# Routed down product of a mixture of experts in three float32r products, with POOL splitting its weights

**Profiler page.** The page is one execution under the profiler, slowest core; times in us unless marked ns, Lnnn a source line. Parts: engine busy times, 40 slices in busy tenths (PEclk is TensorE's granted clock), DMA queues, the critical chain, the costliest instruction groups (busy, mean ns, idle before and its releaser), DMA issues. The chain is left out here.

```text
span 1775.0 us, 30350 instructions
## 1 busy us (share of the span) xinstructions
PE 1484.0 (84%) x9396; PEld 1175.5 (66%) x9397; DVE 1025.1 (58%) x1565; ACT 615.6 (35%) x1078; POOL 981.5 (55%) x682
## 2 busy tenths in 40 slices
PE   2698888887888888887527998799899998987997
PEld 0466666666666666666416887587787877876886
DVE  4488988788797878789455766121121211212676
ACT  0444444443443444344222232232233322322332
POOL 1465766666565666666430576665665466433664
PEclk7899998898998989899657999899999999998999
DMA  6400010102001010100022354454444444432453
GB/s 209 166 1 1 19 60 13 66 6 71 0 29 48 12 65 12 65 6 24 6 77 72 105 165 133 168 164 142 154 154 154 153 154 142 153 96 89 128 165 105
DMA packets 94615, 157.59 MB, mean 89 GB/s; under 512 B 7512, under 2 KB 72536, under 8 KB 94304
## 3 DMA queue, kind: packets, MB, share of 16 engines
q1 hardware_dynamic: 59872, 99.70, 16.9%
q0 software_dynamic: 11008, 33.57, 5.8%
q10 hardware_dynamic: 23680, 23.60, 4.2%
HBM read 103.85 MB, written 52.99 MB: 88 GB/s over the span
## 5 line engine op out<-in xcount | busy, mean ns | idle before, releaser
L628 POOL TENSOR_TENSOR q_by_head<-qT,blocks 128x1024 f32<-128x1024 f32 x132 | 260.3, 1995 | 105.3 <-DVE qT L699 104.7
L428 PE MATMUL pS<-q_by_head,kT 128*128 128x512 f32 x512 | 247.6, 629 | 16.6 <-DVE kT L691 16.4
L1394 POOL TENSOR_TENSOR w_hi<-raw,nought 128x1024 fp32r<-128x1024 f32 x64 | 121.1, 1892 | 185.8 <-DMA raw<-in_rw 173.5
L1531 DVE TENSOR_TENSOR r_prod<-r_U,r_act_g 128x512 f32<-128x512 f32 x84 | 58.1, 692 | 268.1 <-ACT r_act_g L1493 268.1
L428 PEld LDWEIGHTS pS<-q_by_head,kT 128*128 128x128 f32 x512 | 98.5, 202 | 119.2 <-issue 117.3
L1450 PE MATMUL r_D<-w_down,aT 128*128 x672 | 159.2, 380 | 1.7 <-ACT r_ys L1507 1.7
L1396 POOL TENSOR_TENSOR w_lo<-raw,w_hi 128x1024 fp32r<-128x1024 f32 x64 | 151.6, 2368 | 5.0
L1493 ACT ACTIVATE r_act_g<-r_G 128x512 f32<-128x512 f32 x84 | 50.2, 597 | 248.8 <-PE r_U L87 248.8
L1450 PEld LDWEIGHTS r_D<-w_down,aT 128*128 128x128 f32 x672 | 121.3, 191 | 15.3 <-issue 2.3
L649 POOL TENSOR_SCALAR_AFFINE_SELECT A<-A 128x1536 f32<-128x1536 f32 x64 | 107.2, 1675 | 27.5 <-ACT A L596 27.5
L1009 POOL DMA_INDIRECT slot_rows<-s_to_scale,s_where x64 | 72.6, 1135 | 86.2 <-DVE s_where L1160 68.2
(11 more groups left out here) (209 smaller groups left out, 4091.1 us busy)
## 6 DMA issues: line engine op xcount, KB each, us to landing
raw<-in_rw SPq DMA_DIRECT2D x64, 512.0 KB, 5.5
w_down<-in_rw SPq DMA_DIRECT2D x32, 512.0 KB, 3.7
slot_rows<-X SPq DMA_DIRECT2D x24, 512.0 KB, 6.3
r_rows<-slot_rows ACTq DMA_DIRECT2D x44, 256.0 KB, 3.0
slot_results<-r_ys ACTq DMA_DIRECT2D x42, 256.0 KB, 3.0
X<-in_x SPq DMA_DIRECT2D x8, 1024.0 KB, 12.7
h_rows<-h POOLq DMA_DIRECT2D x32, 256.0 KB, 2.6
s_rows<-h_rows SPq DMA_DIRECT2D x16, 512.0 KB, 4.4
```

The source lines that it names most:

```text
L428: mm = pe.matmul(pS4[:, n, :].rearrange("p (h l) -> p h l", h=4), kT[p % 2][:, c, l], q_by_head[:, c, h:h + 4, l], start=True, stop=True)
L628: ins = pool.tensor_tensor(q_by_head[:, c, :, l], qT[p % 2][:, c, l].rearrange("p (o l) -> p o l", o=1).broadcast_to([P, HC, P]), blocks[: ...
L1394: pool.tensor_tensor(w_hi[:, k, w], raw[k][:, w], nought[:, :].broadcast_to([P, W3]), ALU.add).then_inc(w_lead, 1)
```

**Timings so far.**

- median of 3 runs: 1778.14 us
- the profiled execution: its own time 1774.96 us, span in the profile 1775.0 us
- busy in the span: TensorE, VectorE, ScalarE, POOL: 84%, 58%, 35%, 55%
- 1110 to 1590 us (most of the routed stage), of 480 us: TensorE, VectorE, ScalarE, POOL busy: 440.37, 91.90, 144.19, 271.30 us
- granted TensorE clock there, share of full speed: 0.96
- L1450, the down product: records, mean duration: 672, 380 ns
- L1394, POOL makes a leading part of 128x1024: x64, mean 1892 ns
- L1396, POOL makes a rest of 128x1024: x64, mean 2368 ns
- L649, POOL, one input of 128x1536 (attention stage): x64, mean 1675 ns
- L1531, VectorE multiplies PSUM by SBUF, 128x512: x84, mean 692 ns
- first and last start of L1450: 1134.3 and 1607.3 us

**Reference program.**

```python
topk_ids = jnp.argmax(x @ gate_w, axis=-1)
xs = x * sigmoid(max logit)
order = jnp.argsort(topk_ids)                 # 8192 rows, sorted by expert
g = ragged_dot(xs[order], routed_gate_w, n)   # 256 -> 512, one matrix per expert
u = ragged_dot(xs[order], routed_up_w, n)     # 256 -> 512
d = ragged_dot(silu(g) * u, routed_down_w, n) # 512 -> 256
```

**Patch.** The down product of a tile becomes four `mm3` (12 float32r products of 256 columns) in place of four float32 products. ScalarE's copy of the turned product out of PSUM now writes its float32r leading part, and VectorE gets one more instruction per tile, which subtracts that from PSUM for the rest. POOL makes the leading part by a copy with one input, where it added a broadcast zero before, and splits all three thirds of an expert's weights. The raw down weights land in one buffer of their own, and SP waits for the whole split of expert e-1 before it loads those of expert e; POOL waits for the down products of expert e-2 before it writes their split.

```diff
-    w_hi, w_lo = sb("w_hi", [P, 2, 2 * W3], F32R), sb("w_lo", [P, 2, 2 * W3], F32R)
-    w_down = sb("w_down", [P, 2, W3])
-    nought = sb("nought", [P, 1])
+    raw_down = sb("raw_down", [P, W3])
+    w_hi, w_lo = sb("w_hi", [P, 2, WEL], F32R), sb("w_lo", [P, 2, WEL], F32R)
...
-    aT = [sb(f"aT{n}", [P, IC, P]) for n in range(2)]
+    a_hi = [sb(f"r_a_hi{n}", [P, IC, P], F32R) for n in range(2)]
+    a_lo = [sb(f"r_a_lo{n}", [P, IC, P], F32R) for n in range(2)]
... SP, load(e, k, n)
                 for j in range(2):
                     if not isinstance(e, int):
-                        sp.wait_ge(w_ready, e * 2 + (j - 3))
+                        sp.wait_ge(w_ready, e * 3 + (j - 5))
                     sp.dma_start(raw[k][:, j * W3:(j + 1) * W3], w[:, j * W3:(j + 1) * W3]).then_inc(raw_in[k][j], 16)
-                if not isinstance(e, int):
-                    first_tile = sp.value_load(start_i[0:1, bass.ds(e - 1, 1)], min_val=1, max_val=SLOT_TILES)
-                    sp.wait_ge(s["down_done"], first_tile)
-                sp.dma_start(w_down[:, k, :], w[:, 2 * W3:3 * W3]).then_inc(raw_in[k][2], 16)
+                if not isinstance(e, int) or e:
+                    sp.wait_ge(w_ready, e * 3)
+                sp.dma_start(raw_down[:, :], w[:, 2 * W3:3 * W3]).then_inc(raw_in[k][2], 16)
... POOL, split(e, k, n)
-                for j in range(2):
+                for j in range(3):
                     w = slice(j * W3, (j + 1) * W3)
                     pool.wait_ge(raw_in[k][j], n * 16 + 16)
                     if not isinstance(e, int):
                         if j == 0:
                             pool.wait_ge(s["gu_done"], first_tile)
+                        if j == 2:
+                            pool.wait_ge(s["down_done"], first_tile)
                         apart(pool, noted, e)
-                    pool.tensor_tensor(w_hi[:, k, w], raw[k][:, w], nought[:, :].broadcast_to([P, W3]), ALU.add).then_inc(w_lead, 1)
-                    pool.wait_ge(w_lead, e * 2 + (j + 1))
-                    pool.tensor_tensor(w_lo[:, k, w], raw[k][:, w], w_hi[:, k, w], ALU.subtract).then_inc(w_ready, 1)
-                pool.wait_ge(raw_in[k][2], n * 16 + 16)
-                pool.sem_inc(down_in, 1)
+                    source = raw[k][:, w] if j < 2 else raw_down[:, :]
+                    pool.tensor_copy(w_hi[:, k, w], source).then_inc(w_lead, 1)
+                    pool.wait_ge(w_lead, e * 3 + (j + 1))
+                    pool.tensor_tensor(w_lo[:, k, w], source, w_hi[:, k, w], ALU.subtract).then_inc(w_ready, 1)
... TensorE, down(it, k)
-                pe.wait_ge(down_in, expert + 1)
-                wait(pe, "a_out", through(it, k))
+                pe.wait_ge(w_ready, expert * 3 + 3)
+                wait(pe, "alo", through(it, k))
                 wait(pe, "y_out", through(it, k - 1))
                 for j in range(IC):
-                    mm = pe.matmul(pD[:, 0:E], aT[k % 2][:, j, :], w_down[:, bass.ds(slot, 1), j * E:(j + 1) * E].rearrange("p a w -> p (a w)"),
-                                   start=j == 0, stop=j == IC - 1)
+                    at = 2 * W3 + j * E
+                    mm = mm3(pe, pD[:, 0:E], (a_hi[k % 2][:, j, :], a_lo[k % 2][:, j, :]),
+                             (weights(w_hi, slot, at, E), weights(w_lo, slot, at, E)), j == 0, j == IC - 1)
... ScalarE
-                        act.activation(aT[j % 2][:, :, :], pA[:, :].rearrange("p (j l) -> p j l", j=IC), ACT.Copy).then_inc(s["a_out"], 1)
+                        act.activation(a_hi[j % 2][:, :, :], pA[:, :].rearrange("p (j l) -> p j l", j=IC), ACT.Copy).then_inc(s["ahi"], 1)
... VectorE
+                    if not behind(2):
+                        j = k - 2
+                        wait(dve, "ahi", through(it, j))
+                        dve.tensor_tensor(a_lo[j % 2][:, :, :], pA[:, :].rearrange("p (j l) -> p j l", j=IC),
+                                          a_hi[j % 2][:, :, :], ALU.subtract).then_inc(s["alo"], 1)
```

More of the change, by code:

```diff
@@ L1325, in routed @@
     pA, pD = ps("A"), ps("D")
-    names = "turned xhi xlo gu_done silu_done mul_done aturned a_out down_done y_out"
+    names = "turned xhi xlo gu_done silu_done mul_done aturned ahi alo down_done y_out"
     s = {n: sem(n) for n in names.split()}
@@ L1329, in routed @@
     raw_in = [[sem(f"raw_in{n}{j}") for j in range(3)] for n in range(2)]
-    w_lead, w_ready, down_in, nought_set, noted = sem("w_lead"), sem("w_ready"), sem("down_in"), sem("nought_set"), g["noted"]
+    w_lead, w_ready, noted = sem("w_lead"), sem("w_ready"), g["noted"]
     def wait(eng, name, value):
@@ L1392, in split @@
                             pool.wait_ge(s["gu_done"], first_tile)
+                        if j == 2:
+                            pool.wait_ge(s["down_done"], first_tile)
                         apart(pool, noted, e)
-                    pool.tensor_tensor(w_hi[:, k, w], raw[k][:, w], nought[:, :].broadcast_to([P, W3]), ALU.add).then_inc(w_lead, 1)
-                    pool.wait_ge(w_lead, e * 2 + (j + 1))
-                    pool.tensor_tensor(w_lo[:, k, w], raw[k][:, w], w_hi[:, k, w], ALU.subtract).then_inc(w_ready, 1)
-                pool.wait_ge(raw_in[k][2], n * 16 + 16)
-                pool.sem_inc(down_in, 1)
-            pool.memset(nought[:, :], 0.0).then_inc(nought_set, 1)
-            pool.wait_ge(nought_set, 1)
+                    source = raw[k][:, w] if j < 2 else raw_down[:, :]
+                    pool.tensor_copy(w_hi[:, k, w], source).then_inc(w_lead, 1)
+                    pool.wait_ge(w_lead, e * 3 + (j + 1))
+                    pool.tensor_tensor(w_lo[:, k, w], source, w_hi[:, k, w], ALU.subtract).then_inc(w_ready, 1)
             split(0, 0, 0)
@@ L1425, in gate_up @@
                 slot = tile_slot(it, k)
-                pe.wait_ge(w_ready, expert * 2 + 2)
+                pe.wait_ge(w_ready, expert * 3 + 2)
                 wait(pe, "xlo", through(it, k))
@@ L1437, in turn_product @@
                 wait(pe, "mul_done", through(it, k))
-                wait(pe, "a_out", through(it, k - 1))
+                wait(pe, "alo", through(it, k - 1))
                 for j in range(IC):
```

**Outcome.** New time over old: 1.0119, so slower.

The changed kernel took 1798.78 us (median of 4 runs, 1796.23 to 1801.66) against 1778.24 us before in the same comparison: 1.0119 times as long, with a 95% interval of 1.0106 to 1.0132, so about 20.5 us slower. The forecast was 1753 us.

The account below looks back on a forecast made before the run. The prediction took TensorE, busy 440 of 480 us, to bound the routed stage. From 1778 us it took 17 us for the down product and 8 us for the weights, giving 1753 us, range 1738 to 1772.

Parts of the forecast that it names:

- What bounds the stage: Routed stage: TensorE is the limit, busy 440 of 480 us, with the other engines working a step or more earlier.
- The down product, 1.73 to 1.43 us with 0.09 us for a switch: TensorE, each tile: four float32r groups replace float32; the first float32r product after float32 costs 0.09 us; 17 us over 84 tiles.
- The weights, 8 us: Between experts: raw gate weights issued earlier give back 8 of TensorE's 33.4 us wait for POOL; three thirds to split limit it.
- POOL's copy, about 1.2 us: POOL's weight split: one-input copy about 1.2 us, with 2.37 us, so 10.7 us per expert against 8.5 before.
- the strongest way to the other side: POOL becomes the limit: copy stays 1.89 us, third piece waits for down products, 1795 us; slower overall given 0.12.
- VectorE's subtraction lies in idle time: VectorE, each tile: the added subtraction of about 0.7 us fits its idle time, so it adds nothing to the sum.

**Why the prediction was wrong.**

The prediction said 1753 us; the changed kernel took 1798.78 us, 1.0119 times as long as before.

The main cause: TensorE's sequencer, the part that works through its program, has more to do per tile than the array, and it became the limit of the routed stage. It carries out the register loads of each tile itself, four that take 0.7 to 0.8 us each with their checks, and the address operations of each group of products. The new down product shortens the array's tile, from 5.19 us with float32 to 4.84 us with float32r products where nothing holds it up, but gives the sequencer two address operations for each of its four groups where the float32 product had one, 1.00 us in place of 0.51 us in the tiles looked at. At the median from 1250 to 1550 us a tile takes the sequencer 5.9 us in the changed kernel, with pauses of 0.5 us in all these 300 us, and TensorE waits in 82 of 84 tiles ahead of the gate products (the weight loader's idle time there rose from 41.4 to 96.2 us). With only the slot's two loads per tile replaced by a register operation, and all else of the change kept, the kernel took 1715.8 us, 83 us less; the same edit in the kernel before gave 6 us. With one load more the changed kernel took 48.9 us more. With the four loads moved to other places and none removed it took 1789.07 us, 10 us less. Single register loads also took longer more often (over 0.4 us: 41 of 336 after, 12 of 336 before); why, no run shows.

Point by point:

- **What bounds the stage** ("TensorE bounds the routed stage: it is busy 440 of 480 us"). This is the step that failed. It was nearly true of the kernel before, but the sum then took it for granted that products which get shorter move together, and had no term for the sequencer. A busy share tells of the array, not of the sequencer that feeds it; the loads are not counted as busy and were hidden with little to spare. This could have been read in the trace of before: the sequencer took 5.4 us for a tile, and its load for the gate product at 1306.81 us began at 1304.5, behind 1.73 us of down products that the change shortens. In place of a gain of 0.2 us per tile, a tile went from 5.28 to 5.88 us at the median from 1250 to 1550 us.
- **The down product, 1.73 to 1.43 us with 0.09 us for a switch, so 0.2 us per tile and 17 us.** The product itself came out at 1.50 to 1.51 us as forecast. But the term was too small: with half of the loads gone in both kernels, a tile from 1250 to 1550 us takes 5.19 us at the median with float32 down products and 4.84 us with float32r ones, so 0.35 us per tile: 0.22 in the down products, 0.07 in the transposes before them (0.43 to 0.36), which the prediction left out, and the rest in the gate and up products. Over 84 tiles that is an estimate of 29 us. Between the kernel with the down product back in float32 (1750.95 us) and that with half the loads (1715.8 us) lie 35 us, part of them because the sequencer is still the limit of the former.
- **The weights, 8 us.** The mechanism was right and the size too small. With the down product back in float32 and the rest kept, the kernel took 1750.95 us, 24 us less than before, and TensorE's wait for POOL was 5.4 us in place of 33.4. Nearly the whole wait had been late raw weights: POOL's wait for them fell from 173.5 to 10.3 us there, and to 10.8 us in the changed kernel. For the 8 us the prediction gave a reason why it would not be more (three thirds to split), but no working. That run does not part the order of loads from the quicker copy.
- **POOL's copy, about 1.2 us.** It took 1.04 us, and POOL did not become the limit, so the strongest way to the other side that was named (POOL, 1795 us) gave nearly the right time for a wrong reason. Its wait did come, on POOL's side: 131.8 us in all ahead of the third piece, nearly all of them for down products. But it held up little: in the changed kernel TensorE waited 9.0 us for POOL.
- **VectorE's subtraction lies in idle time.** Right: 0.68 us each, and without it the changed kernel took 1798.04 us, as with it.

From kernel to kernel: 24 us less with the new weight path alone, 35 us less with the new down product and half of the loads, 83 us more with all four loads, in all 24 us slower than the 1775.03 us of the kernel before in the comparison of the first of these runs; in the changed kernel's own comparison 20.5 us were measured. This is a way through measured kernels and no separate check of the cause.

**What to carry to other kernels.**

When products get shorter but more, ask what the sequencer does for them: register loads, checks and address arithmetic per tile, added up and set against the array's time for that tile. Idle time of the weight loader put down to "issue", in every tile and about equally long, is its sign; a row that names another engine for some of those waits can be a chance meeting, and a run without that engine's work settles it. The cure here was fewer loads, not other places for them, and only with it is the shorter product worth having: the change is 20.5 us slower with four loads in a tile and 55 us faster (1771.15 to 1715.8 us) with two.

**What the runs showed of the hardware.**

- How far TensorE's sequencer is ahead of the array goes by its work. At its load of the expert number ahead of a gate product, from 1250 to 1550 us, 1 to 10 products were still to start in the changed kernel, with four register loads in a tile, and at most 16 with two; under float32 down products, a record counted as one, at most 17 with either. Whether the queue ends there or something else holds the sequencer, no run shows.
- The address operations of a group of three float32r products took the sequencer 0.25 us, those of one float32 product 0.13 us. With four register loads beside them the sequencer needed 5.9 us for a tile whose products the array does in 4.84 us.
- A register load on TensorE's sequencer mostly takes 0.3 us by its record (the longest 1.04 us), but the next instruction of the kind comes 0.7 to 0.8 us later, with 151 ns and 18 ns for the check of its bounds among it. One more of them per tile cost 0.58 us of kernel time.
- POOL's one-input copy from float32 to float32r of 128x1024 took 1037 to 1039 ns, against 1892 ns for adding a broadcast zero to the same input:

```profile
L1396 POOL CAST w_hi<-raw 128x1024 fp32r<-128x1024 f32 x64 | 66.5, 1039 | 26.2 <-PE r_U L87 15.4 <-DMA raw<-in_rw 10.8
```
